# A bidirectional GRU layer over 8 cores: the loads of x, the order of the prologue, and one pair of waits

**Trace summary.** The page is one execution under the profiler, slowest core; times in us unless marked ns, Lnnn a source line. Parts: engine busy times, 40 slices in busy tenths (PEclk is TensorE's granted clock), DMA queues, the critical chain, the costliest instruction groups (busy, mean ns, idle before and its releaser), DMA issues.

```text
span 459.6 us, 19388 instructions; the slowest of 8 cores (453.1 to 459.6 us)
## 1 busy us (share of the span) xinstructions
PE 388.0 (84%) x8122; PEld 290.2 (63%) x8122; DVE 339.6 (74%) x1159; ACT 266.8 (58%) x1043; POOL 235.3 (51%) x533
## 2 busy tenths in 40 slices
PE   0000099989999999999999899999999999998993
PEld 0000093228888888888887688888888888875551
DVE  0544773338888888888888788888888888886993
ACT  1000002338888888888887788888888888870000
POOL 1100005005777777777776677777777777772000
PEclk9999999999999999999999999999999999999998
DMA  8999900000000000000000000000000000004998
GB/s 206 202 223 220 337 8 1 0 0 5 4 3 4 5 3 4 4 3 4 4 3 4 4 4 5 3 4 4 4 4 4 3 4 4 3 4 134 342 338 285
DMA packets 9951, 27.55 MB, mean 60 GB/s; under 512 B 1544, under 2 KB 1544, under 8 KB 8584
## 3 DMA queue, kind: packets, MB, share of 16 engines
q1 hardware_dynamic: 5808, 18.88, 15.3%
q10 hardware_dynamic: 4056, 7.45, 5.0%
HBM read 13.73 MB, written 12.58 MB: 57 GB/s over the span
## 4 chain that ended last, share of the span: by engine, by line
DVE 46%; ACT 16%; PE 15%; issue 7%; DVEq 0%; POOL 0%
DVE bank L698 17%; DVE t_sb L693 17%; ACT n_gate L372 16%; DVE u L709 11%; PE bank L598 7%; PE bank L440 3%; PE bank L445 3%; DVE x_low L724 0%; PE bank L417 0%; DVE seq_rows L684 0%; DVE seq_cols L684 0%; DVEq L65 0%; PE bank L478 0%; ACT h_turned L377 0%; POOL h L300 0%
## 5 line engine op out<-in xcount | busy, mean ns | idle before, releaser
L300 POOL TENSOR_TENSOR h<-v,u 128x128 f32<-128x128 f32 x256 | 116.6, 455 | 111.0 <-DVE u L709 111.0
L522 PE MATMUL bank<-h,wts 64*64 64x128 f32 x2024 | 166.0, 282 | 0.1
L522 PEld LDWEIGHTS bank<-h,wts 64*64 64x64 f32 x2024 | 104.3, 132 | 46.2 <-POOL h L300 46.2
L306 POOL TENSOR_TENSOR hsum<-hsum,h 128x128 f32<-128x128 f32 x256 | 118.7, 464 | 0.1
L709 DVE SCALAR_TENSOR_TENSOR u<-bank,n_gate 128x128 f32<-128x128 f32 x256 | 74.7, 292 | 39.8 <-ACT n_gate L372 39.6
L516 PE MATMUL bank<-u,wr_minus 64*64 64x128 f32 x1012 | 102.4, 279 | 0.0
L372 ACT ACTIVATE n_gate<-bank 128x128 f32<-128x128 f32 x256 | 71.1, 278 | 47.5 <-DVE bank L698 47.5
L522 PE MATMUL bank<-v,wts 64*64 64x128 f32 x1012 | 97.5, 269 | 0.0
L368 ACT ACTIVATE bank<-bank,bz 128x128 f32<-128x128 f32 x256 | 84.9, 332 | 0.5 <-PE bank L522 0.5
L698 DVE TENSOR_TENSOR bank<-bank,t_sb 128x128 f32<-128x128 f32 x256 | 76.7, 300 | 8.8
L693 DVE TENSOR_TENSOR t_sb<-bank,r 128x128 f32<-128x128 f32 x256 | 74.7, 292 | 3.2 <-ACT r L361 1.3
(11 more groups left out here) (74 smaller groups left out, 588.3 us busy)
## 6 DMA issues: line engine op xcount, KB each, us to landing
x_low<-x SPq DMA_DIRECT2D x6, 1024.0 KB, 41.4
x_high<-x SPq DMA_DIRECT2D x8, 512.0 KB, 28.0
out<-x_low SPq DMA_DIRECT2D x16, 256.0 KB, 4.2
out<-x_low ACTq DMA_DIRECT2D x16, 256.0 KB, 4.4
out<-x_high SPq DMA_DIRECT2D x16, 128.0 KB, 3.7
out<-x_high ACTq DMA_DIRECT2D x16, 128.0 KB, 4.3
x_low<-x SPq DMA_DIRECT2D x3, 512.0 KB, 13.5
hsum<-prologue_weights ACTq DMA_DIRECT2D x1, 576.0 KB, 7.6
```

The costliest lines, as they stand in the source:

```text
L300: pool.tensor_tensor(h[:, c, t % 2, :], v[:, c, :], u[:, c, :], ALU.subtract).then_inc(h_made_or_added, 1)
L306: pool.tensor_tensor(px, px, lanes_of(h[:, c, t % 2, :], c), ALU.add).then_inc(h_made_or_added, 1)
L522: last = pe.matmul(ps[lanes, 0:N], wh[lanes, gate, lanes], what[lanes], start=False, stop=True, skip_group_check=True)
```

**Timings so far.**

| what | value |
|---|---|
| time, median of 3 (lowest, highest) | 465.79 us (458.83, 467.71) |
| the profiled execution: time / span of its slowest core | 461.42 us / 459.6 us |
| spans of the eight cores | 453.1 to 459.6 us |
| busy share PE / DVE / ACT / POOL | 84% / 74% / 58% / 51% |
| granted TensorE clock, mean of a core | 0.989 to 0.997 |
| HBM read | 13.73 MB |

**Reference program.**

```python
v = groupnorm(x)                                  # x (8, 192, 128, 128) f32, 32 groups of 6 channels
def direction(v, transpose, reverse):             # right, down, left, up
    xs  = v as (b, lines, T=128, c), reversed in T if reverse
    seq = xs @ Wi.T + bi                          # 192 -> 64
    gru: r = sigmoid(xr + hr); z = sigmoid(xz + hz); n = tanh(xn + r * hn)
         h = (1 - z) * n + z * h                  # x_gates = seq @ W_ih.T + b_ih, hg = h @ W_hh.T + b_hh
    return (hs @ Wo.T + bo), put back in place
out = x + (right + down + left + up) / 4
```

**Patch.** The two transfers of a "high" piece, each to 64 partitions, become one transfer to all 128, with a source pattern of two by 64 rows. ScalarE issues the two transfers of weights only once pieces 1 and 7 of x have landed, and loads its table ahead of them. The preparation of weights on VectorE moves from ahead of the tile statistics to behind the last step of the group norm's statistics. In `make_t1` the wait for r is written ahead of the wait for the products.

```diff
--- before.py
+++ after.py
@@ -246,9 +246,8 @@
                 if kind == "low":
                     sp.dma_start(x_low[:, px], x_px[0:P, px]).then_inc(piece_loaded[i], 16)
                 else:
-                    for k in range(2):
-                        there = slice(k * HALF + px.start, k * HALF + px.stop)
-                        sp.dma_start(x_high[HALVES[k], px], x_px[P:C, there]).then_inc(piece_loaded[i], 16)
+                    halves = x_px[P:C, :].rearrange("c (k q) -> k c q", k=2)
+                    sp.dma_start(x_high[:, px], halves[:, :, px]).then_inc(piece_loaded[i], 16)
 
             for i, pair in enumerate(pair_order):
                 px = slice(pair * TILE, (pair + 1) * TILE)
@@ -316,9 +315,13 @@
 
         @block.scalar
         def _(act):
+            act.preload_act_table(ACT.Sigmoid)
+
+
+            act.wait_ge(piece_loaded[1], 16)
             act.dma_start(pro, prologue_weights).then_inc(w_loaded, 16)
+            act.wait_ge(piece_loaded[7], 16)
             act.dma_start(wts[:, :], weights).then_inc(w_loaded, 16)
-            act.preload_act_table(ACT.Sigmoid)
             act.wait_ge(bias_step, 1)
             b_in = w_at["b_ih"][0] + 2
             for k in (1, 3):
@@ -617,20 +620,8 @@
             for c in range(2):
                 dve.memset(h[:, c, 1, :], 0.0).then_inc(h_zeroed, 1)
 
-            dve.wait_ge(w_loaded, 32)
-            dve.tensor_tensor(bz[:, :], b_ih[:, 1:2], b_hh[:, 1:2], ALU.add).then_inc(w_ready, 1)
-            dve.tensor_scalar(wo[:, :, :], wo[:, :, :], 0.25, None, ALU.mult).then_inc(w_ready, 1)
-            for lanes in HALVES:
-                dve.tensor_scalar(wr_minus[lanes, :], wh[lanes, 0, lanes], -1.0, None, ALU.mult).then_inc(w_ready, 1)
-
-
-            dve.memset(br[:, :], 0.0).then_inc(br_step, 1)
-            dve.wait_ge(br_step, 1)
-            dve.tensor_scalar(br[:, :], br[:, :], b_ih[:, 0:1], b_hh[:, 0:1], ALU.add, ALU.add).then_inc(br_step, 1)
-
-
             for i, (kind, first, n) in enumerate(pieces()):
-                dve.wait_ge(piece_loaded[i], 16 if kind == "low" else 32)
+                dve.wait_ge(piece_loaded[i], 16)
                 for m in range(first, first + n):
                     at, src = (m, x_low) if kind == "low" else (TILES + m, x_high)
                     dve.bn_stats(bn[:, at, :], tile_of(src, m)).then_inc(bn_done, 1)
@@ -676,6 +667,17 @@
             stat(dve.tensor_tensor(bseq[:, :], stat_ps[:, 16:17], weight("bi"), ALU.add))
             after(STATS)
 
+            dve.wait_ge(w_loaded, 32)
+            dve.tensor_tensor(bz[:, :], b_ih[:, 1:2], b_hh[:, 1:2], ALU.add).then_inc(w_ready, 1)
+            dve.tensor_scalar(wo[:, :, :], wo[:, :, :], 0.25, None, ALU.mult).then_inc(w_ready, 1)
+            for lanes in HALVES:
+                dve.tensor_scalar(wr_minus[lanes, :], wh[lanes, 0, lanes], -1.0, None, ALU.mult).then_inc(w_ready, 1)
+
+
+            dve.memset(br[:, :], 0.0).then_inc(br_step, 1)
+            dve.wait_ge(br_step, 1)
+            dve.tensor_scalar(br[:, :], br[:, :], b_ih[:, 0:1], b_hh[:, 0:1], ALU.add, ALU.add).then_inc(br_step, 1)
+
 
             for pair in range(1, PAIRS, 2):
                 for back in range(2):
@@ -685,11 +687,11 @@
 
             def make_t1(t, c):
 
+                dve.wait_ge(r_ready[c], t + 1)
                 if t == 0:
                     dve.wait_ge(n_has_x[c], 2)
                 else:
                     dve.wait_ge(pre_n[c], t)
-                dve.wait_ge(r_ready[c], t + 1)
                 dve.tensor_tensor(t1_sb[:, c, :], hn_ps[c][:, 0:N], r[:, c, :], ALU.mult).then_inc(t1_ready[c], 1)
 
             def make_t2(t, c):
```

**After the run.** Run time went up by 14.2%.

| | before | after |
|---|---|---|
| time, median (lowest to highest) | 464.33 us (458.83 to 467.71) | 526.11 us (525.39 to 526.84) |
| ratio, 95% interval | | 1.142 (1.132 to 1.151) |
| the profiled execution: time / span of its slowest core | 461.42 / 459.6 us | 526.84 / 525.0 us |

A forecast was written before the change was run, and what follows sets the result against it. The prediction took transfers to set the pace of the loading stage, which the change acts on. The 459 to 466 us of before, less 16 us, gave about 447 us, range 438 to 457.

The forecast's parts named there:

- Loading is bound by the transfers: Loading stage: landings of x, not VectorE's 2.47 us per group of four tiles, set the statistics' end at 63.09 us.
- the halves over 64 partitions use engine time that their bytes don't need: Loading: DMA engines fully busy move only 210 GB/s with 64-partition halves in flight, 378 GB/s with only 128-partition pieces left.
- With all pieces over 128 partitions the load moves at 300 to 380 GB/s: Loading: 13.7 MB in 36 to 46 us; statistics end at 40 to 49 us, a gain of 14 to 23 us.
- The strongest other way: Joined transfer on fewer DMA engines or no faster than two halves, r wait costing 0.03 us a half step: 470 us.
- The preparation moves behind the statistics at no cost: Weight preparation on VectorE: its 1.4 us move behind the statistics, beside a projection that TensorE bounds.
- Taking the statistics first gains nothing beyond: Loading stage: running tile statistics ahead of weight preparation adds no gain beyond that of the faster transfers.
- Naming r first at t1: Scan: waiting for r first expected to give nothing, at most 0.03 us on each of 255 half steps, 8 us either way.

**Why the prediction was wrong.**

The main cause: the joined upper-channel transfer ran on two of the sixteen DMA engines (a DMA share of 0.13), at 54 GB/s. With that edit alone the kernel took 520.4 us, in one execution, against 463.7 before, 56.7 us of a loss of 62. The other part of any size is the moved preparation of weights, which GpSimd's clearing of a 128x8192 buffer holds up: moved alone it makes the kernel 1.4% slower (1.010 to 1.018).

Point by point:

- **Loading is bound by the transfers, and the halves over 64 partitions use engine time that their bytes don't need.** Right. With one transfer over 128 partitions whose rows lie at one stride (which puts the upper channels in another order than the weights expect) the kernel took 450.05 us, 0.970 of before, at 336 to 351 GB/s instead of about 210, and the statistics ended at 47 to 49 us where 40 to 49 was forecast. The forecast of 447 us is what that transfer gives, to 3 us; it is not the transfer of the diff.
- **With all pieces over 128 partitions the load moves at 300 to 380 GB/s.** This is the step that failed. It read the width of the destination and not how a transfer is dealt out over engines. The diff's source is written as two blocks of 64 rows; the trace shows a share of 0.13, two engines, and 54 GB/s for as long as such a transfer is alone. A source written as four blocks of 32 rows gave a share of 0.25, four engines, and about 104 GB/s; 128 rows in one level gave all sixteen. The statistics ended at 119.6 us on the slowest core, not at 40 to 49.
- **The strongest other way: fewer engines or no faster than the halves, and a wait for r that costs, 470 us.** The mechanism was named and its price was put at nothing: the 470 us are the time before and 8 us for the wait for r. All ways to be over 2% slower together were given 0.06. An estimate from sizes and the measured rate: the two busiest engines carry 2.1 MB each of upper channels and 0.6 MB of all the rest, 100 us at 27 GB/s, and the last upper piece was used from 107 us on. `SyncE` stood up to 24 us at one issue, against 14 us before, so later pieces were asked for later too.
- **The preparation moves behind the statistics at no cost, beside a projection that TensorE bounds.** Wrong, by 7.4 us in the stage. It was priced at its durations where it stood, 1.4 us, and not against what runs on GpSimd at its new place. Its 0.40 us row, the scaling of the output weights, took 7.09 us beside the clearing, TensorE then waited 5.4 us, and ran its next eight products in 3.68 us at a lower granted clock, instead of 1.94.
- **Taking the statistics first gains nothing beyond.** Right as far as the time shows. With everything but the joined transfer the kernel was 1.4% slower, as with the preparation moved alone. The statistics ended at 60.4 us on the slowest core against 63.1, and 4 us earlier in the mean of the eight cores, which differ by up to 10 us.
- **Naming r first at t1: nothing, at most 8 us either way.** The scan took 308.2 to 309.5 us on the eight cores of each of the two kernels that have it, and 309.4 to 311.6 us in the six that do not. That is some 1.7 us, 7 ns on a half step, to the good. It was not run alone, so that the order of the waits does it is not shown; the moved preparation does not (310.2 to 311.6 us with it alone).

**What to carry to other kernels.**

Before two transfers are joined, look at the outermost level of both sides' patterns: with 128 partitions on the other side each time, an outermost count of 2, 4 and 128 went with 2, 4 and 16 of the 16 DMA engines here. In a profile a DMA share that stands at 2/16 or 4/16 beside an idle consumer is the sign. Before VectorE work is moved to another place, look at what GpSimd does there: a row of 0.4 us between SBUF tensors became one of 7 us beside a 6.9 us clearing.

**What the hardware showed that was not expected.**

- By the rate over the engines that showed busy, one DMA engine moved 25 to 27 GB/s when only two or four of them were busy, but 13 to 16 GB/s with all sixteen at a share of 1.0 while halves or four-block transfers were in flight, and 21 to 22 GB/s in the run whose transfers all went over 128 partitions in one level. A busy share of 1.0 did not mean full rate. What in the mixed stretches lowers it was not settled.
- The order in which two waits that are both nearly met are written ahead of an instruction went with a scan shorter by about 7 ns a half step in the two kernels that have the new order (wait for r first); no kernel had it as its only edit.
- When a VectorE row of 6.86 us was held up beside the clearing, four rows behind it, which take 0.74 us elsewhere, showed 3.6 to 6.6 us, and all five ended within 0.02 us of each other. That reads as rows standing in line, by which VectorE's busy time overstates its work.
